# First loads, prologue and third projection of a fused attention and expert kernel, reordered

## The chip, the cores and the metric

One Trainium2 chip, all 8 of its cores. Each core works on its own 8 of the 64 sequences and never talks to the others; the weights are repeated. The metric is the device time of the slowest core in microseconds (us), lower is better. Before: 420.04 us, the median of three runs (418.97 to 420.3).

## The reference, cut to what matters

```python
h = einsum(patches(x), W) + b + pos_emb           # 16 image tokens per sequence
h = concatenate([h, txt], axis=1)                 # and 128 text tokens: 144 x 256
n = layernorm(h)
h = h + (n + attention1(n))                       # 16 heads of 16, fc at the end
n = layernorm(h)
h = h + ffn(n)                                    # RMS norm, latent attention with rotary keys, 2 of 8 experts
```

Only the embedding and the start of `attention1` matter here: for each sequence a layer norm (mean, variance, normalised input `xn`), the projections to queries and keys, scores, softmax, weighing by the values and the output projection `fc`.

## The kernel before, in words

The activations lie transposed: 256 features in two tiles (`DT` = 2) of 128 partitions, 144 tokens (`T`) in the columns, sequence after sequence in `h`. All five engines run lists of operations written out by hand, with semaphores between them. Part E is the embedding, A the first attention, R and B the second, M the experts. The order within an engine is the order in the lists of `build`; a wait holds all that comes behind it on that engine.

**Loads.** SyncE issues embedding weights in three pieces, the text of sequence 0 (`load_text(sp, 0)`), `wqk` and `bqk`, then `wv bv half fcw fcb`, the other seven texts, and the four weights of R. ScalarE issues the patches in three pieces, the bias and `e_pos`. GpSimd issues small tables and, later, the three `load_owner` (constant rows of the stacks). `add_position` on VectorE (L124) needs the product, `e_pos` and the first text.

**Norm of sequence n.** GpSimd adds the two feature tiles (`add_tiles`, L609), TensorE multiplies the sum by a matrix of 1/256 (`mean`, L311), VectorE subtracts (`centre`, L458) and squares (`square`, L615; from sequence 3 on GpSimd does it), GpSimd adds the squares (`add_squares`, L621), TensorE again (`var`, L318), ScalarE takes logarithm and exponential (`inv_std`, L555 and L557), VectorE or GpSimd multiplies (`normalise`, L465).

**Projection and stacks.** TensorE projects queries and keys in fp32 (`project_qk`, L330, two halves of four matrix products; each fp32 product is two records in the trace). ScalarE evicts them (`qk_out`, L564) and cuts off a first bf16 part (`first_part`, L572); GpSimd forms what is left (`rest_one`, L633); ScalarE takes the second part (`second_part`, L578), GpSimd the third (`third_part`, L639). SyncE writes the parts to DRAM (`a_spill`, L277) and reads them back as six slots of a stack of 96 partitions (`a_stacks`, L282): the semaphores `c1`, `c2`, `c3` open the writes, `spill0`, `spill1`, `spill2` (landings of the writes) the reads. Three stacks exist (`STAGES`). The read of slot 0 stood before the write of the third part.

**Scores.** `scores` (L368) and `scores_rem` (L377) take four heads at a time (groups 0 to 3, banks 4-5, 0-1, 2-3, 4-5) only for the maxima: VectorE reduces them (`maxima`, L495, L497), splits them in bf16 parts (`split_max`, L506 to L512), TensorE turns them (`turn_max`, L389, L390), ScalarE copies the rows (`max_rows`, L585), VectorE spreads them into the stack (`spread_max`, L519). The scores are then computed a second time, transposed and with the maximum taken off (`scores_t`, L410), and go through the exponential (`exps`, L592). GpSimd copies the last keys of a stack (`copy_keys_rem`, L489).

**Order.** Ahead of the loop three sequences (`FIRST` = 3) are normalised and projected, all into banks 4 and 5, which the first scores use too; so `scores(0, 0)` waits for the eviction of all three. `mean(3)` stands ahead of the first scores and `var(3)` between them. Round s of the loop then computes the transposed scores of s, the plain ones of s + 1, the projection of s + 3 and the norm of s + 4. `B.load_weights` follows stack 2 on SyncE; GpSimd loads B's tables just ahead of the loop.

```python
A.mean(pe, 2)
B.absorb_value(pe)
A.var(pe, 2)
A.project_qk(pe, 2, 0)
A.project_qk(pe, 2, 1)
A.mean(pe, 3)
```

## Time and profile before

| | us |
|---|---|
| median of three runs | 420.04 |
| the profiled execution's own time | 418.99 |
| its span, core 3, the slowest | 417.2 |
| spans of the 8 cores | 415.2 to 417.2 |
| busy: TensorE / VectorE / ScalarE / GpSimd | 362.3 / 243.3 / 226.2 / 163.9 |

The span runs from the first to the last instruction of one core; the execution's time has launch and end around it. All times in the rows are from the span's start, on core 3 unless a group says otherwise. Two mean granted clocks are seen, 1.0 (2.4 GHz) and 0.5 (1.2 GHz). A row of a timeline gives the start, the time until the group's last end, the engine (PE is TensorE, DVE VectorE, ACT ScalarE, POOL GpSimd, SPq and ACTq the issuing of DMAs), the line of the kernel, the operation with what it writes and reads, and in brackets how long the engine stood idle before it and what released it.

### The profile page before, as it was taken

What the parts mean: (1) busy time and instruction counts of PE and PEld (TensorE: products, weight loads), DVE (VectorE), ACT (ScalarE), POOL (GpSimd) and SP (SyncE); (2) the same over time, 40 slices, a digit from 0 to 9 for tenths busy, and PEclk for the clock granted to TensorE, in tenths of its full rate; (3) what the DMA queues carried; (4) which work ended last, traced back from release to release, by engine and by line L of the source; (5) the groups of instructions that cost most, each with busy time, mean ns of one, the idle gap of its engine ahead of it and who ended that gap; (6) DMA issues with size and microseconds to landing.
All of it is one profiled execution on the core that took longest, in us unless ns stands there. A gap on an engine that the chain in (4) does not pass through costs nothing.

```text
span 417.2 us, 9937 instructions; the slowest of 8 cores (415.2 to 417.2 us)
## 1 busy us (share of the span) xinstructions
PE 362.3 (87%) x3776; PEld 310.0 (74%) x3776; DVE 243.3 (58%) x679; ACT 226.2 (54%) x513; POOL 163.9 (39%) x193
## 2 busy tenths in 40 slices
PE   4477589888898788999999899998799999999996
PEld 4465467676675567878787778776678989998996
DVE  5163679888888828456575757563642443544433
ACT  1154166768756645567676767676554453343331
POOL 2255345565433516251715242433402633442331
PEclk9596599999999789999999999999989999999999
DMA  7968855644550222434333332313000000100101
GB/s 174 302 145 175 159 165 131 134 109 89 111 133 0 51 66 61 97 108 121 78 120 81 113 85 70 90 26 96 19 2 2 2 0 2 38 2 0 39 1 38
DMA packets 22527, 33.73 MB, mean 81 GB/s; under 512 B 5916, under 2 KB 14012, under 8 KB 22480
## 3 DMA queue, kind: packets, MB, share of 16 engines
q1 hardware_dynamic: 20896, 31.84, 30.0%
q0 software_dynamic: 864, 0.85, 1.6%
q8 instruction: 30, 0.49, 0.5%
q10 hardware_dynamic: 720, 0.41, 0.5%
q14 instruction: 17, 0.14, 0.1%
HBM read 18.54 MB, written 5.90 MB: 59 GB/s over the span
## 4 chain that ended last, share of the span: by engine, by line
PE 41%; issue 17%; DVE 14%; ACT 12%; POOL 12%; DMA 2%; ACTq 0%; POOLq 0%; DVEq 0%
PE psum L1433 10%; PE psum L1458 5%; PE psum L996 3%; DMA e_pos<-in_pos 2%; POOL b_roped_lo L1221 2%; PE psum L450 2%; ACT b_stack_b L1160 2%; PE psum L330 2%; DVE m_up L1476 1%; POOL a_rest L633 1%; POOL b_x L1210 1%; PE psum L875 1%; PE psum L968 1%; POOL a_part L639 1%; ACT b_rz L1191 1%
## 5 line engine op out<-in xcount | busy, mean ns | idle before, releaser
L1433 PE MATMUL psum<-m_xn,m_up 128*128 128x384 f32 x324 | 61.5, 339 | 0.0
L1433 PEld LDWEIGHTS psum<-m_xn,m_up 128*128 128x128 f32 x324 | 56.2, 188 | 0.9 <-issue 0.6
L1629 POOL TENSOR_TENSOR m_hidden<-m_hidden,m_hidden 128x384 fp32r<-128x384 f32 x26 | 26.9, 1034 | 57.8 <-ACT m_hidden L1608 57.8
L1608 ACT ACTIVATE m_hidden<-m_hidden 128x384 fp32r<-128x384 f32 x26 | 13.6, 525 | 46.8 <-DVE m_hidden L1544 41.0
L1541 DVE TENSOR_TENSOR m_gated<-psum,m_silu 128x384 f32<-128x384 f32 x23 | 12.8, 558 | 40.2 <-PE psum L1433 25.8
L1215 POOL TENSOR_TENSOR b_with_cos<-b_raw,b_rope_cos 128x720 f32<-128x720 f32 x8 | 13.7, 1714 | 56.2 <-ACT b_raw L1142 56.2
L1458 PE MATMUL psum<-m_hidden,m_down 128*128 128x384 f32 x156 | 31.2, 336 | 0.0
L592 ACT ACTIVATE a_prob<-psum 128x576 f32<-128x576 f32 x32 | 20.8, 649 | 14.6 <-PE psum L420 14.2
L330 PE MATMUL psum<-a_xn,a_wqk 128*128 128x144 f32 x128 | 22.9, 336 | 5.4 <-DVE a_xn L465 3.1
L1458 PEld LDWEIGHTS psum<-m_hidden,m_down 128*128 128x128 f32 x156 | 27.5, 188 | 0.0
L495 DVE TENSOR_REDUCE a_nmax<-psum 128x4 f32<-128x576 f32 x32 | 24.1, 754 | 3.7 <-PE psum L377 3.1
L330 PEld LDWEIGHTS psum<-a_xn,a_wqk 128*128 128x128 f32 x128 | 20.1, 225 | 7.0 <-issue 4.6
L1232 POOL TENSOR_TENSOR b_ot<-b_ouz,b_rz 128x576 f32<-128x576 f32 x8 | 14.7, 1843 | 26.1 <-ACT b_rz L1193 26.1
L1176 ACT ACTIVATE b_prob<-psum 128x512 f32<-128x512 f32 x32 | 18.9, 591 | 9.2 <-PE psum L944 9.2
L1069 DVE TENSOR_REDUCE b_nmax<-psum 128x4 f32<-128x512 f32 x32 | 21.2, 681 | 2.2 <-PE psum L904 2.1
L875 PE MATMUL psum<-b_xr,b_wq_rope 128*128 128x144 f32 x128 | 17.8, 292 | 2.6 <-DVE b_xr L1031 2.1
L633 POOL TENSOR_TENSOR a_rest<-a_qk,a_part 128x288 f32<-128x288 f32 x16 | 11.8, 738 | 20.8 <-ACT a_part L572 20.8
L1160 ACT ACTIVATE b_stack_b<-b_stacks 128x512 bf16<-128x512 f32 x32 | 18.2, 616 | 2.2 <-DMA b_stacks<-b_roped_lo 2.2
L939 PE MATMUL psum<-b_stacks,b_roped_hi 128*128 128x512 f32 x32 | 19.3, 603 | 0.0
L875 PEld LDWEIGHTS psum<-b_xr,b_wq_rope 128*128 128x128 f32 x128 | 16.1, 190 | 3.9 <-DVE b_xr L1031 3.2
L858 PE MATMUL psum<-b_xr,b_wq_nope 128*128 128x144 f32 x128 | 17.5, 290 | 1.2 <-ACT a_probrem L593 0.8
L1601 ACT ACTIVATE m_silu<-psum 128x384 f32<-128x384 f32 x27 | 13.1, 486 | 9.9 <-PE psum L1433 9.8
(249 smaller groups left out, 1002.0 us busy)
## 6 DMA issues: line engine op xcount, KB each, us to landing
a_stacks<-a_spill SPq DMA_DIRECT2D x48, 144.0 KB, 3.8
a_spill<-a_part SPq DMA_DIRECT2D x32, 144.0 KB, 2.8
b_stacks<-b_nope SPq DMA_DIRECT2D x64, 72.0 KB, 2.0
b_stacks<-b_roped_hi SPq DMA_DIRECT2D x32, 72.0 KB, 2.0
b_stacks<-b_roped_lo SPq DMA_DIRECT2D x32, 72.0 KB, 2.1
m_raw_up<-in_up SPq DMA_DIRECT2D x4, 512.0 KB, 4.5
m_raw_down<-in_down SPq DMA_DIRECT2D x4, 256.0 KB, 4.5
h<-in_txt SPq DMA_DIRECT2D x2, 448.0 KB, 7.3
```

The costliest lines, as they stand in the source:

```text
L330: mm = pe.matmul(ps[:, qk_bank(n, which), t * T:(t + 1) * T], wqk[:, k, 2 * which + t, :], xn[n % STAGES][:, k, :], start=(k == 0), stop=( ...
L495: dve.tensor_reduce(nmax[:, 0, HPG * g:HPG * g + HPG].rearrange("p (b j) -> p b j", b=2), two_heads(b).rearrange("p b (j k) -> p b j k", j ...
L592: act.activation(prob[g % 2][:].rearrange("p (b j) q -> p b (j q)", b=2), two_heads(b), ACT.Exp, scale=HD1 ** -0.5)
L858: mm = pe.matmul(ps[:, first_bank(n) + g // 2, (g % 2) * T:(g % 2 + 1) * T], wq_nope[:, k, g, :], xr[:, k, :], start=(k == 0), stop=(k == ...
L875: mm = pe.matmul(ps[:, first_bank(n) + g // 3, (g % 3) * T:(g % 3 + 1) * T], w, xr[:, k, :], start=(k == 0), stop=(k == DT - 1))
L939: pe.matmul(b, roped_hi[p][:, GROUPS, 0:P], q, start=False, stop=False)
L1069: dve.tensor_reduce(nmax[:, HPG * G:HPG * G + HPG], ps[:, G % 2, :].rearrange("p (m k) -> p m k", m=HPG), AX.X, ALU.max, negate=True).then ...
L1160: act.activation(stack_b[:, own, :], places(p)[:, own, 0:P].bitcast(F32), ACT.Copy).then_inc(sem["cast"], 1)
L1176: act.activation(prob_of(s, G)[:], ps[:, 4 + G % 2, :].rearrange("p (m q) -> p m q", m=HPG), ACT.Exp, scale=0.125).then_inc(sem["exp"], 1)
L1433: mm = pe.matmul(gu[b][w][:, 0:width], up_parts[a][:, i, k, w, :], xn_parts[p][x][:, k, :], start=(j == 0 and k == 0), stop=(j == 2 and k ...
L1458: mm = pe.matmul(y[t][:, 0:width], down_parts[a][:, i, t * P:(t + 1) * P], hidden_parts[b][x][:], start=(i == 0 and j == 0), stop=(i == AL ...
L1629: pool.tensor_tensor(hidden_parts[b][1][:], hidden[b][:], hidden_parts[b][0][:].bitcast(F32), ALU.subtract).then_inc(sem["lo"], 1)
```

## The change

- **First loads.** `load_qk_weights` waits until the second pieces of embedding weights and patches have landed. The text is loaded in three lots: sequence 0, sequences 1 and 2 (now ahead of `wv`), sequences 3 to 7; the last lot and `fcw`, `fcb` form `load_late`, which SyncE issues right behind stack 0, ahead of stack 1. `add_tiles(3)` on GpSimd and the first `fc` wait for it. `load_owner` waits for the first `xn`.
- **Norm.** For sequences 0 to 2 TensorE adds the two tiles itself, by two products into one bank, in `mean` and in `var`; GpSimd's `add_tiles` and `add_squares` stay for sequences 3 to 7.
- **Stack 0.** The third part's write is issued ahead of the first read.
- **Third projection.** Sequence 2 is projected into banks 0 and 1, after the first maxima are turned, its second half behind `scores(0, 3)`; `mean(3)` and `var(3)` follow, the latter right ahead of the loop. The evictions and parts of sequence 2 move behind accordingly, its last second part and its third parts into round 0.

```diff
@@ -218,7 +218,7 @@
     def qk_bank(n, which):
-        return (4 if n < FIRST else 0) + which
+        return (4 if n < FIRST - 1 else 0) + which
@@ -240,17 +240,25 @@
     def load_text(sp, i):
-        own = slice(0, 1) if i == 0 else slice(1, seqs)
+        own = (slice(0, 1), slice(1, FIRST), slice(FIRST, seqs))[i]
+        landed = (embed_sem["small"], sem["text1"], sem["late"])[i]
         for d in range(DT):
-            sp.dma_start(h[:, d, own, IMG_TOK:], dram["txt"][:, d, own]).then_inc(embed_sem["small"] if i == 0 else sem["text1"], 16)
+            sp.dma_start(h[:, d, own, IMG_TOK:], dram["txt"][:, d, own]).then_inc(landed, 16)
     def load_weights(sp):
-        for dst, name in ((wv, "wv"), (bv, "bv"), (half, "half"), (fcw, "fcw"), (fcb, "fcb")):
+        for dst, name in ((wv, "wv"), (bv, "bv"), (half, "half")):
             sp.dma_start(dst[:], dram[name]).then_inc(sem["weights"], 16)
+    def load_late(sp):
+
+        load_text(sp, 2)
+        for dst, name in ((fcw, "fcw"), (fcb, "fcb")):
+            sp.dma_start(dst[:], dram[name]).then_inc(sem["late"], 16)
+
     def load_qk_weights(sp):
+        sp.wait_ge(embed_sem["weights1"], 32)
         for dst, name in ((wqk, "wqk"), (bqk, "bqk")):
@@ -262,6 +270,8 @@
     def load_owner(pool, i):
+        if i == 0:
+            pool.wait_ge(sem["xn"], 1)
         pool.dma_start(blocks(i)[SPLIT * HD1:, :, 1], dram["owner"]).then_inc(sem["owner"], 16)
@@ -292,10 +302,14 @@
...
+        if n == 0:
+            sp.wait_ge(sem["c3"], 2 * n + 2)
+            write(2, 2)
         need_all(sp, (sem["spill0"], 32 * (n + 1)), (sem["st"], GROUPS * (n + 1 - STAGES)))
         read(0, 0, 0)
-        sp.wait_ge(sem["c3"], 2 * n + 2)
-        write(2, 2)
+        if n > 0:
+            sp.wait_ge(sem["c3"], 2 * n + 2)
+            write(2, 2)
         sp.wait_ge(sem["spill1"], 16 * (n + 1))
@@ -306,23 +320,40 @@
     def mean(pe, n):
-        pe.wait_ge(sem["xs"], n + 1)
         need(pe, sem["lnv"], n)
-        pe.matmul(ps[:, STAT_BANK, 0:T], ones_avg[:], xs[:], start=True, stop=True).then_inc(sem["mean"], 1)
+        if n >= FIRST:
+            pe.wait_ge(sem["xs"], n + 1 - FIRST)
+            pe.matmul(ps[:, STAT_BANK, 0:T], ones_avg[:], xs[:], start=True, stop=True).then_inc(sem["mean"], 1)
+            return
+        if n == 0:
+            pe.wait_ge(embed_sem["embedded"], 1)
+        elif n == 1:
+            pe.wait_ge(sem["text1"], 16 * DT)
+        for d in range(DT):
+            mm = pe.matmul(ps[:, STAT_BANK, 0:T], ones_avg[:], h[:, d, n, :], start=(d == 0), stop=(d == DT - 1))
+        mm.then_inc(sem["mean"], 1)
     def var(pe, n):
-        pe.wait_ge(sem["sqs"], n + 1)
         pe.wait_ge(sem["xc"], n + 1)
-        need(pe, sem["h1"], n - FIRST - 1)
-        pe.matmul(ps[:, STAT_BANK, 0:T], ones_avg[:], sqs[:], start=True, stop=True).then_inc(sem["var"], 1)
+        if n >= FIRST:
+            pe.wait_ge(sem["sqs"], n + 1 - FIRST)
+            need(pe, sem["h1"], n - FIRST - 1)
+            pe.matmul(ps[:, STAT_BANK, 0:T], ones_avg[:], sqs[:], start=True, stop=True).then_inc(sem["var"], 1)
+            return
+        pe.wait_ge(sem["sq"], n + 1)
+        for d in range(DT):
+            mm = pe.matmul(ps[:, STAT_BANK, 0:T], ones_avg[:], sq[:, d, :], start=(d == 0), stop=(d == DT - 1))
+        mm.then_inc(sem["var"], 1)
     def project_qk(pe, n, which):
...
             pe.wait_ge(sem["xn"], n + 1)
-        if n < FIRST:
+        if n < FIRST - 1:
             need(pe, sem["qk"], 2 * (n - 1) + which + 1)
+        elif n < FIRST:
+            pe.wait_ge(sem["max"], 2)
         else:
@@ -351,7 +382,7 @@
...
             if s == 0:
-                pe.wait_ge(sem["qk"], 2 * FIRST)
+                pe.wait_ge(sem["qk"], 2 * (FIRST - 1))
             else:
@@ -395,7 +426,7 @@
...
         if g == 0:
-            if 0 < s <= seqs - FIRST:
+            if s <= seqs - FIRST:
                 pe.wait_ge(sem["qk"], 2 * (s + FIRST))
@@ -440,6 +471,8 @@
     def fc(pe, s, stats, n_stats):
         pe.wait_ge(sem["ot"], s + 1)
+        if s == 0:
+            pe.wait_ge(sem["late"], LATE)
         need(pe, sem["h1"], s)
@@ -601,17 +634,18 @@
     def add_tiles(pool, n):
-        if n == 0:
-            pool.wait_ge(embed_sem["embedded"], 1)
-        elif n == 1:
-            pool.wait_ge(sem["text1"], 16 * DT)
+        if n == FIRST:
+            pool.wait_ge(sem["late"], LATE)
         need(pool, sem["mean"], n)
...
     def square(engine, n):
         engine.wait_ge(sem["xc"], n + 1)
-        need(engine, sem["sqs"], n)
+        if n <= FIRST:
+            need(engine, sem["var"], n)
+        else:
+            need(engine, sem["sqs"], n - FIRST)
         engine.tensor_tensor(sq[:], xc[:], xc[:], ALU.mult).then_inc(sem["sq"], 1)
@@ -660,7 +694,7 @@
...
-    W_QK, WEIGHTS, TABLES, CONST = 16 * 2, 16 * 5, 16 * 4, 2
+    W_QK, WEIGHTS, LATE, TABLES, CONST = 16 * 2, 16 * 3, 16 * (DT + 2), 16 * 4, 2
@@ -1863,11 +1897,13 @@
...
                 A.load_qk_weights(sp)
+                A.load_text(sp, 1)
                 A.load_weights(sp)
-                A.load_text(sp, 1)
                 R.load(sp)
...
                     A.stack(sp, s)
+                    if s == 0:
+                        A.load_late(sp)
                     if s == 2:
@@ -1910,9 +1946,6 @@
...
                 A.var(pe, 2)
-                A.project_qk(pe, 2, 0)
-                A.project_qk(pe, 2, 1)
-                A.mean(pe, 3)
                 pe.wait_ge(a_sem["tables"], A.TABLES)
@@ -1921,11 +1954,14 @@
...
                 A.scores_rem(pe, 0, 2)
-                A.var(pe, 3)
                 A.turn_max(pe, 0, 0)
+                A.project_qk(pe, 2, 0)
                 A.scores(pe, 0, 3)
                 A.scores_rem(pe, 0, 3)
+                A.project_qk(pe, 2, 1)
+                A.mean(pe, 3)
                 A.turn_max(pe, 0, 1)
+                A.var(pe, 3)
                 for s in range(seqs):
@@ -2086,7 +2122,6 @@
...
                 A.normalise(dve, 2)
-                A.centre(dve, 3)
                 A.maxima(dve, 0, 0)
@@ -2095,6 +2130,7 @@
...
                 A.split_max(dve, 0, 1)
+                A.centre(dve, 3)
                 A.spread_max(dve, 0, 2)
@@ -2212,7 +2248,7 @@
...
                 act.wait_ge(a_sem["w_qk"], A.W_QK)
-                for n in range(3):
+                for n in range(2):
                     for which in range(2):
@@ -2221,11 +2257,16 @@
...
                 A.max_rows(act, 0, 0)
+                for which in range(2):
+                    A.qk_out(act, 2, which)
+                    A.first_part(act, 2, which)
+                A.second_part(act, 2, 0)
                 A.max_rows(act, 0, 1)
+                A.inv_std(act, 3)
                 for s in range(seqs):
...
                     A.exps(act, s, 0)
-                    if s > 0 and u < seqs:
+                    if u < seqs:
                         A.second_part(act, u, 1)
@@ -2329,37 +2370,26 @@
...
             def _(pool):
                 A.load_tables(pool)
-                A.add_tiles(pool, 0)
-                A.add_squares(pool, 0)
-                A.add_tiles(pool, 1)
                 for i in range(A.STAGES):
                     A.load_owner(pool, i)
-                A.rest_one(pool, 0, 0)
-                A.rest_one(pool, 0, 1)
-                A.add_squares(pool, 1)
-                A.third_part(pool, 0, 0)
-                A.third_part(pool, 0, 1)
-                A.add_tiles(pool, 2)
-                A.rest_one(pool, 1, 0)
-                A.rest_one(pool, 1, 1)
-                A.add_squares(pool, 2)
-                A.third_part(pool, 1, 0)
-                A.third_part(pool, 1, 1)
+                for n in range(2):
+                    A.rest_one(pool, n, 0)
+                    A.rest_one(pool, n, 1)
+                    A.third_part(pool, n, 0)
+                    A.third_part(pool, n, 1)
                 A.add_tiles(pool, 3)
+                A.copy_keys_rem(pool, 0)
                 A.rest_one(pool, 2, 0)
                 A.rest_one(pool, 2, 1)
+                A.add_norm(pool, 0, 0)
                 A.square(pool, 3)
                 A.add_squares(pool, 3)
-                A.copy_keys_rem(pool, 0)
-                A.third_part(pool, 2, 0)
-                A.third_part(pool, 2, 1)
-                A.add_norm(pool, 0, 0)
                 A.normalise(pool, 3)
...
                     n, u, m, k, b, p = s + 1, s + 2, s + 3, s + 4, s + 4 - seqs, s % 2
-                    if s > 0 and u < seqs:
+                    if u < seqs:
                         A.third_part(pool, u, 0)
...
                     if s > 0:
```

## Rows read from the trace of the kernel before

**Rows 1.** TensorE's timeline, core 3: start us, us, engine, line, operation [idle before <-releaser].

```profile
47.21 0.64 PE L410 MATMUL psum<-a_stacks 128*128 128x144 bf16 x4
47.65 0.69 PE L368 MATMUL psum<-a_stacks 96*128 96x144 bf16 x4
...
61.29 0.41 PE L410 MATMUL psum<-a_stacks 128*128 128x144 bf16 x4
...
74.16 0.41 PE L410 MATMUL psum<-a_stacks 128*128 128x144 bf16 x4
```

**Rows 2.** The same timeline, up to the first scores.

```profile
4.68 4.96 PE L115 MATMUL psum<-e_patches,e_weights 128*128 128x128 f32 x24 [4.68 <-DMA e_weights<-in_tok_w]
...
17.38 4.18 PE L330 MATMUL psum<-a_xn,a_wqk 128*128 128x144 f32 x16 [1.47 <-DVE a_xn L465]
...
38.16 0.64 PE L368 MATMUL psum<-a_stacks 96*128 96x144 bf16 x4 [0.35 <-ACT a_qk L564]
```

**Rows 3.** Timeline of VectorE and GpSimd of core 3, start of the kernel.

```profile
11.32 0.61 DVE L124 SCALAR_TENSOR_TENSOR h<-psum,e_bias,e_pos 128x128 f32<-128x128 f32 x2 [3.99 <-DMA e_pos<-in_pos]
13.49 0.46 DVE L458 TENSOR_TENSOR a_xc<-h,psum 128x288 f32<-128x288 f32 x1 [1.56 <-PE psum L311]
...
12.01 0.48 POOL L609 TENSOR_TENSOR a_xs<-h 128x144 f32<-128x144 f32 x1 [8.44 <-DVE h L124]
```

**Rows 4.** Timeline of TensorE of core 0.

```profile
6.94 3.74 PE L115 MATMUL psum<-e_patches,e_weights 128*128 128x128 f32 x16 [0.21 <-DMA e_weights<-in_tok_w]
```

**Rows 5.** DMA issues from 0 to 60 us: KB each, median us to landing.

```profile
a_wqk<-in_wqk SPq DMA_DIRECT2D x1, 512.0 KB, 8.2
```

**Rows 6.** Timelines of ScalarE and GpSimd, core 3, parts of the first sequence.

```profile
23.63 0.44 ACT L578 ACTIVATE a_part<-a_rest 128x288 bf16<-128x288 f32 x1 [0.58 <-POOL a_rest L633]
...
20.95 0.73 POOL L633 TENSOR_TENSOR a_rest<-a_qk,a_part 128x288 f32<-128x288 f32 x1 [1.27 <-ACT a_part L572]
...
24.01 1.42 POOL L639 TENSOR_TENSOR a_part<-a_rest,a_part 128x288 bf16<-128x288 f32 x2
```

**Rows 7.** Timeline of SyncE's queue, core 3.

```profile
22.75 1.86 SPq L277 DMA_DIRECT2D a_spill<-a_part  x3
...
26.35 0.92 SPq L277 DMA_DIRECT2D a_spill<-a_part  x1
28.37 2.18 SPq L282 DMA_DIRECT2D a_stacks<-a_spill  x5
...
36.72 3.20 SPq L282 DMA_DIRECT2D a_stacks<-a_spill  x5
```

**Rows 8.** Page, part 6: DMA issues of the whole run.

```profile
a_spill<-a_part SPq DMA_DIRECT2D x32, 144.0 KB, 2.8
```

**Rows 9.** DMA issues of 30 to 30.5 and of 36.7 to 40 us.

```profile
a_stacks<-a_spill SPq DMA_DIRECT2D x2, 144.0 KB, 5.1
...
a_stacks<-a_spill SPq DMA_DIRECT2D x5, 144.0 KB, 3.7
```

**Rows 10.** Windows of core 3: us, busy by engine, clock, DMA share, GB/s.

```profile
16.00:22.00 6.00, 4.62 (x22) 4.39 (x25) 0.46 (x1) 2.20 (x7) 2.66 (x5) 0.51 0.99 271
...
33.00:38.00 5.00, 4.69 (x18) 4.34 (x18) 0.22 (x2) 1.73 (x5) 0.73 (x1) 0.50 0.65 157
```

**Rows 11.** VectorE's timeline, core 3: the first sequence's maxima.

```profile
39.09 0.76 DVE L495 TENSOR_REDUCE a_nmax<-psum 128x4 f32<-128x576 f32 x1 [0.79 <-PE psum L377]
...
40.98 1.99 DVE L506 TENSOR_TENSOR a_nmax<-a_nmax_rem,a_quadrant 128x8 f32<-128x8 f32 x1
...
46.41 0.17 DVE L506 TENSOR_TENSOR a_nmax<-a_nmax_rem,a_quadrant 128x8 f32<-128x8 f32 x1
```

**Rows 12.** Groups by line, 16 to 45 us: xcount | busy, mean ns.

```profile
L621 POOL TENSOR_TENSOR a_sqs<-a_sq 128x144 f32<-128x144 f32 x3 | 1.5, 488 | 0.1
...
L627 POOL TENSOR_TENSOR a_res<-h,a_xn 128x288 f32<-128x288 f32 x1 | 0.8, 782 | 0.0
...
L615 POOL TENSOR_TENSOR a_sq<-a_xc 128x288 f32<-128x288 f32 x1 | 0.7, 664 | 0.0
```

More of the change, by code:

```diff
@@ L676, in attention1 @@
         out_even, out_odd, sums, residual, max_rows, inv_std)
-    stage.square = square
+    stage.square, stage.load_late = square, load_late
     stage.copy_keys_rem, stage.spread_max = copy_keys_rem, spread_max
@@ L1810 @@
     "e": "weights0 weights1 weights2 small product embedded ",
-    "a": "nm3 krem rows ou_even ou_odd w_qk owner weights tables const text1 xs mean xc sq sqs var lnv rstd xn res q qk c1 r1 c2 c3 spill0 "
+    "a": "nm3 krem rows ou_even ou_odd w_qk owner weights tables const text1 late xs mean xc sq sqs var lnv rstd xn res q qk c1 r1 c2 c3 spill0 "
          "spill1 spill2 stack0 stack1 stack2 v vout s max nm1 nm2 nmt nt st exp pv z lnz rz ot fc h1 ",
```

## The prediction

> **What bounds it now.** I read the page's engine slices first: TensorE is the busiest engine for most of the span, but its digits are lowest in the first eighth, its clock row drops there more than once, and the DMA row is at its fullest. The change touches only that part, so I went on to the timelines. In steady state the first attention starts one sequence every 74.16 - 61.29 = 12.87 us, while the first of these rounds took 61.29 - 47.21 = 14.08 [rows 1]. These rounds don't depend on when they begin, so whatever the prologue gains or loses should reach the end almost whole. I take the first transposed scores (47.21, called T below) as the end of the prologue.
>
> Back from T: the first scores start at 38.16, and what released them is ScalarE's eviction of the third projection, since both use the same banks [rows 2]. The first stack was ready before. SyncE issued its last five reads from 28.37 to 30.55 [rows 7]; the last took 5.1 us [rows 9], so it landed at about 35.3. So 38.16 - 35.3 = 2.9 us is lost behind the projection, and T follows 47.21 - 38.16 = 9.05 after the scores. Further back, VectorE adds the positions at 11.32, when the DMA of `e_pos` lets it [rows 3], though core 3's product ended at 4.68 + 4.96 = 9.64 [rows 2].
>
> **The first loads.** The wqk load now waits for the second pair of embedding loads, so `e_pos` has less beside it. At best VectorE starts right behind the product: 11.32 - 9.64 = 1.7 us earlier. On core 0 the product ended at 6.94 + 3.74 = 10.68 [rows 4], which leaves 0.6. At worst nothing is gained. I take 1.0, between the two products, and keep 0 and 1.7. In this trace the small ACT load landed only at 11.32, behind everything. A rule fits: the Trainium skill, DMA: Bandwidth & Descriptors, Queues, rings and completion order, says that each DMA engine takes turns between the queues with work. wqk itself: issued at about 6.9 (when the second pair let TensorE go on [rows 4]) and, with the 8.2 us of before [rows 5], there at 15.1, against a first projection at about 16.3. Everything on SyncE's queue behind that wait (texts 1 and 2, wv, bv, half, the absorbed weights) starts later, but 640 KB of text and 256 KB of fcw have left that part, 3.4 us of transfer at 271 GB/s [rows 10], so none should be late. `load_owner` goes out after xn(0), some 2 us sooner than before: free.
>
> **TensorE adds the tiles.** Mean 0 loses GpSimd's 0.48 and a handover, in all the 13.49 - 11.93 = 1.56 from the embedding to `centre` shrinks by about 0.6 [rows 3] and grows by two more passes; a pass costs 4.18 / 16 = 0.26 [rows 2], so 0.5. The variance is alike. Net 0.1 for both, 0.7 if TensorE were at full clock. So xn(0) is 1.1 earlier, between 0.1 and 2.4.
>
> **First stack.** GpSimd no longer runs `add_squares(1)` (0.49 [rows 12]) before the third parts: the second still waits for ScalarE's second part at 24.07 and can end at 24.07 + 0.73 instead of 25.43 [rows 6], 0.6 more. And the third part's write goes out at once instead of at 26.35, behind a read that waits for a landing [rows 7]. What opens reads 2 to 4 is the landing of the second part's write: issued 24.07, landed 28.37, 4.3 us. The write is now issued at 24.07 - 1.1 = 22.97. With the owner load gone from beside it I give it the 2.8 of the whole run's median [rows 8], not 4.3: landed 25.8 (27.3 at worst). From there to the whole stack it was 35.3 - 28.37 = 6.9: so S, the new landing, is 32.7. The lead is 35.3 - 32.7 = 2.6 us; with the best front (2.4) it is 3.9, with the worst (0.1) and 4.3 us for the write 0.1.
>
> **From S to T.** Now the scores wait only for the stack, but the third projection stands inside the chain:
> - scores to maxima 0.93, to the first split 40.98 - 39.09 = 1.89 [rows 2, 11];
> - split, turning, next operation: 47.21 - 46.41 = 0.80 [rows 1, 11];
> - projection 2, first half, 8 of the 16 passes of 4.18: 2.09 [rows 2]; scores 3: 0.8 (0.44 for the four main ones [rows 1], as much for the rest);
> - second half, eviction, first part, up to GpSimd's rest: 20.95 - 17.38 = 3.57 [rows 2, 6];
> - on GpSimd rest 0.73, `add_norm` 0.78, `square` 0.66, `add_squares` 0.49 and 0.3 of handovers: 2.96 [rows 6, 12];
> - var 3, two passes, which now stands right ahead of the loop: 0.55.
>
> Sum 13.6, at the half clock (1.2 GHz) that 33 to 38 us show [rows 10]. The gain is the lead of S, plus the 2.9 us of waiting, minus 13.6 - 9.05 = 4.55: **lead - 1.65**. With 2.6 that is 0.95 us, T at 46.3.
>
> In the sum the first split costs nothing extra. Before, this tiny operation took 1.99 us at 40.98, while GpSimd computed, and 0.17 at 46.41, when GpSimd was idle [rows 11]. Now GpSimd should stand at `add_tiles(3)`, waiting for the late loads. The Trainium skill, GPSIMD Engine Reference, Key points, says that GpSimd shares its SBUF interfaces with VectorE and that the two contend. By that rule, if the late loads end just before the split, 1.8 us come back and the sum turns to -0.9.
>
> **Late loads.** They are issued behind stack 0's reads and carry 896 KB: 3.4 us, landed at about 36.1. `add_tiles(3)`, `copy_keys_rem(0)` and the rests queue behind that wait, but rest (2,0) has nothing to do before about 40, so 3.9 us of slack. Stack 1's writes stand behind them in SyncE's queue. Before, stack 1 landed at 39.5 + 3.7 = 43.2 [rows 7, 9], 7.9 after stack 0; now 32.7 + 3.4 + 7.9 = 44.0, against a need at 46.3 + 0.44. Covered, with 2.7 us left. It caps the whole gain at 47.65 - 44.0 = 3.6. GpSimd's third parts of stack 2 and ScalarE's second one move into the first round, and its B tables go behind as before: stack 2 lands some 4 us later than it did but is first read a round later, and B's weights, five rounds ahead of use, only follow it. I price both at nothing; if stack 2 were late the second round would pay.
>
> **The rivals.**
> 1. *Full clock in the third projection.* From the turning on TensorE has about 6 us of unbroken work. If it were at 2.4 GHz for that, the 16 passes (4.18) and the scores between (0.8) would take half: 2.5 us less, gain 3.4, 416.6; if the clock rises only for the second half, 1.0, gain 2.0, 418.1. Against: it stands idle ahead of S, and in the old kernel the third projection, which followed such a gap, ran at half clock all through 33 to 38 us [rows 10]. A gain above 1.26 also comes if the spill writes speed up further. Chance 0.38.
> 2. *The third projection costs more than the stack's lead: slower.* Place: TensorE between the first turned maxima and var(3). It decides at a lead of 0.4 us or, with GpSimd at work beside the split, at 2.2. Price: core 0's product (front 0.6 + 0.1) and a write of 4.3 us give a lead of 0.7 and a loss of 0.95, 421.0; with the 1.8 us of the split 2.75, 422.8. For: on the cores with the late product most of the front gain isn't there. Against: the owner load does leave the spill's side. Chance 0.13.
> 3. *Stack 1 is late behind the late loads.* At the 157 GB/s of 33 to 38 us [rows 10] the 896 KB take 5.8 and stack 1 lands at 46.4: it just meets the need. It takes away rival 1's gain and leaves the forecast's. Chance 0.05, within 0.3%.
>
> **How the numbers follow.** A measurement of this kernel tells 0.3%, 1.26 us, from no change. The profiled execution took 418.99 us, with 417.2 of span; the median 420.04 stands 1.05 above it, and I subtract from the median: 420.04 - 0.95 = 419.1. My forecast case, a gain that stays between -1.26 and 1.26, has 0.44 and is the likeliest; with rival 3 that makes 0.49 for the same. Faster 0.38, slower 0.13. Range: up to 3 us of gain, which leaves out the last of rival 1, and down to a loss of 1.1, where rival 2 begins: 417.0 to 421.1.
>
> **What would show it.** VectorE's position add at about 10.3, xn(0) at about 15.7; the first scores released by a DMA of `a_stacks` at 32.7, not by `a_qk`; the first split at 0.17 us; projection 2 in two halves with passes of 0.26; var(3) waiting for GpSimd's `a_sqs`; T near 46.3, the next rounds 12.87 apart. Wrong would be: scores at 34 or later, the first split near 2 us, stack 1's scores waiting for a DMA, or a second round longer than before.

## The result and the profile after

The changed kernel takes 422.97 us (median of seven runs), the kernel before in the same seven rounds 419.33. The ratio is 1.0085, 95% interval 1.0061 to 1.0110: about 3.6 us slower, where 419.1 was forecast and 417.0 to 421.1 was the range. One run of 448.51, with one half of the chip at a clock of 0.8, is left out of the ratio. The kernel before took 420.5 to 420.7 in all later rounds, and against that 422.97 is 0.5% more: the size of the loss lies between 0.5 and 0.9%, its sign is clear. The profiled execution took 424.65 us, against 418.99.

The spans of the cores:

```profile
core 0: 422.8 us, clock 0.952
core 1: 418.7 us, clock 0.955
...
core 3: 417.8 us, clock 0.955
...
core 6: 415.0 us, clock 0.967
```

Before, the cores lay between 415.2 and 417.2. Now they spread over 7.8 us, and in this execution core 0 alone sets the time. So core 3, the core of the prediction, shows whether its sums were right, and core 0 shows what was lost.

TensorE's timeline of core 3 (columns as in [rows 1]):

```profile
33.44 0.64 PE L399 MATMUL psum<-a_stacks 96*128 96x144 bf16 x4 [5.14 <-DMA a_stacks<-a_spill]
...
37.11 0.29 PE L420 MATMUL psum<-ident,a_nmax_parts 128*128 128x128 bf16 x1 [1.12 <-DVE a_nmax_parts L545]
...
37.26 2.27 PE L361 MATMUL psum<-a_xn,a_wqk 128*128 128x144 f32 x8
39.32 0.69 PE L399 MATMUL psum<-a_stacks 96*128 96x144 bf16 x4
...
40.18 2.29 PE L361 MATMUL psum<-a_xn,a_wqk 128*128 128x144 f32 x8
...
46.66 0.82 PE L342 MATMUL psum<-a_sqs,ones_avg 128*128 128x144 f32 x2 [3.59 <-POOL a_sqs L655]
47.27 0.69 PE L441 MATMUL psum<-a_stacks 128*128 128x144 bf16 x4
...
63.02 0.42 PE L399 MATMUL psum<-a_stacks 96*128 96x144 bf16 x4 [2.25 <-DMA a_stacks<-a_spill]
```

The first scores are released by the stack and no longer by an eviction, 4.7 us sooner than before [rows 2]. The third projection runs in two halves of 8 passes at half clock (granted clock 0.50 from 38 to 42 us). `var` of sequence 3 waits 3.59 us for GpSimd, and T comes at 47.27, where it was 47.21 [rows 1]. All this is the prologue as it was described, with nothing gained. The last line isn't in the prediction: the scores of round 1 wait 2.25 us for a stack.

On core 0 that wait is twice as long (TensorE's waits of 44 to 95 us: in all, times, longest):

```profile
PE psum L399 <- DMA a_stacks<-a_spill: 4.5, 1, 4.5
```

All eight cores wait for stack 2 or 3 in this stretch, by 1.3 to 4.5 us in all (three of them for stack 3 alone); in the kernel before none does.

SyncE's queue and GpSimd's timeline, core 0:

```profile
45.06 6.59 SPq L287 DMA_DIRECT2D a_spill<-a_part  x3
51.70 0.43 SPq L292 DMA_DIRECT2D a_stacks<-a_spill  x1
53.55 0.32 SPq L287 DMA_DIRECT2D a_spill<-a_part  x1
55.65 5.80 SPq L292 DMA_DIRECT2D a_stacks<-a_spill  x5
```

```profile
50.95 0.61 POOL L825 DMA_DIRECT2D b_masks<-in_masks  x1
51.55 0.53 POOL L827 DMA_DIRECT2D b_onehot<-in_onehot  x1
52.10 1.43 POOL L673 TENSOR_TENSOR a_part<-a_rest,a_part 128x288 bf16<-128x288 f32 x2
```

The writes of stack 2 stretch over 6.59 us, because ScalarE's last second part now stands behind the first exponentials. GpSimd issues B's two tables in the middle of it and casts the third parts only behind them. The chain of waits of core 0 runs through exactly these pieces (start, us, what):

```profile
51.55 0.53 POOL b_onehot L827
52.08 0.02 issue
52.10 1.44 POOL a_part L673 x2
...
53.55 5.80 DMA a_spill<-a_part
...
59.72 6.90 DMA a_stacks<-a_spill
66.62 0.04 issue
66.66 0.66 PE psum L399 x4
```

A write of 144 KB takes 5.80 us here and a read of as much 6.90, where the median write of the run before took 2.8 [rows 8]. But that median is not these writes'. In the kernel before, too, the third part's write stood beside the two tables, issued at 44.29 and 44.89 on core 3:

```profile
40.03 1.35 SPq L277 DMA_DIRECT2D a_spill<-a_part  x3
...
44.43 0.42 SPq L277 DMA_DIRECT2D a_spill<-a_part  x1
44.89 3.77 SPq L282 DMA_DIRECT2D a_stacks<-a_spill  x5
```

There the third part's write took 5.5 us on the mean of the cores, and the last second part's, earlier and beside the reads of stack 1, 4.1; in the change it is 5.3 and 3.9. What is new is when they are issued, the second part's and the third's: 9.2 and 7.2 us later. Stack 2 lands at 63.2 on the mean, where it was 56.3, and the first scores that read it stood at about 60.8 before.

### The profile page after: what moved, and what is told of

Same layout as the page of the kernel before. It is cut to its first block, busy times and chain, and to the rows that moved or that the text cites. A ratio compares the mean times of both kernels' runs of the same rounds, so it can differ in the third digit from the quotient of the medians.

```text
span 422.8 us, 9954 instructions; the slowest of 8 cores (415.0 to 422.8 us)
## 1 busy us (share of the span) xinstructions
PE 365.5 (86%) x3788; PEld 312.6 (74%) x3788; DVE 241.7 (57%) x679; ACT 226.0 (53%) x513; POOL 161.8 (38%) x187
## 3 DMA queue, kind: packets, MB, share of 16 engines
q1 hardware_dynamic: 20928, 31.84, 30.5%
## 4 chain that ended last, share of the span: by engine, by line
PE 39%; issue 16%; DVE 14%; ACT 13%; POOL 9%; DMA 5%; SPq 2%; ACTq 0%; POOLq 0%; DVEq 0%
PE psum L1467 10%; PE psum L1492 5%; PE psum L1030 3%; PE psum L361 2%; SPq L838 2%; ACT b_stack_b L1194 2%; PE psum L483 2%; POOL b_roped_lo L1255 2%; DMA e_patches<-in_patches 2%; DMA a_stacks<-a_spill 2%; DVE m_up L1510 1%; DMA a_spill<-a_part 1%; ACT b_rz L1225 1%; POOL a_part L673 1%; POOL b_x L1244 1%
## 5 line engine op out<-in xcount | busy, mean ns | idle before, releaser
L1642 ACT ACTIVATE m_hidden<-m_hidden 128x384 fp32r<-128x384 f32 x26 | 13.7, 525 | 46.8 <-DVE m_hidden L1578 41.0
L1575 DVE TENSOR_TENSOR m_gated<-psum,m_silu 128x384 f32<-128x384 f32 x23 | 12.8, 558 | 40.2 <-PE psum L1467 25.8
L1249 POOL TENSOR_TENSOR b_with_cos<-b_raw,b_rope_cos 128x720 f32<-128x720 f32 x8 | 13.7, 1714 | 57.0 <-ACT b_raw L1176 57.0
L1492 PE MATMUL psum<-m_hidden,m_down 128*128 128x384 f32 x156 | 31.2, 336 | 0.0
L399 PE MATMUL psum<-a_stacks 96*128 96x144 bf16 x128 | 15.1, 246 | 9.6 <-DMA a_stacks<-a_spill 9.6
```

What stands on the lines that cost most here:

```text
L1492: mm = pe.matmul(y[t][:, 0:width], down_parts[a][:, i, t * P:(t + 1) * P], hidden_parts[b][x][:], start=(i == 0 and j == 0), stop=(i == AL ...
```

## The experiments

The table gives means over the eight cores of one profiled execution each, worked out from the cores' timelines: S is the start of the first scores, T that of the first transposed ones, T3 that of round 3, "end" the last instruction. The column "spans" is the mean over the cores in all executions that count in the ratio (the kernel before: those of the later rounds); its standard error is 0.1 to 0.25 us, for e7 0.6. The ratio is to the kernel before in the same rounds, with its interval, and goes by the slowest core.

| kernel | S | T | T3 | end | T3 to end | spans | ratio |
|---|---|---|---|---|---|---|---|
| before | 37.7 | 46.4 | 86.3 | 416.1 | 329.8 | 416.5 | 1 |
| the change | 34.0 | 47.7 | 89.4 | 418.3 | 328.9 | 418.0 | 1.0085 [1.0061, 1.0110] |
| e1 parts early | 34.3 | 48.0 | 87.6 | 417.2 | 329.6 | 417.1 | 1.0001 [0.9973, 1.0030] |
| e2 tables late | 34.5 | 48.0 | 87.8 | 417.7 | 330.0 | 417.5 | 1.0006 [0.9984, 1.0029] |
| e3 both | 34.4 | 48.1 | 87.7 | 417.5 | 329.9 | 417.7 | 1.0026 [1.0003, 1.0048] |
| e4 projection back | 38.7 | 47.8 | 87.2 | 416.9 | 329.7 | 417.1 | 1.0014 [0.9989, 1.0039] |
| e5 loads only | 38.8 | 47.6 | 87.2 | 416.8 | 329.5 | 417.4 | 1.0041 [1.0015, 1.0067] |
| e6 norm only | 37.8 | 46.5 | 85.8 | 415.6 | 329.8 | 415.7 | 0.9972 [0.9942, 1.0001] |
| e7 projection only | 35.9 | 49.2 | 91.7 | 421.9 | 330.1 | 420.6 | 1.0122 [1.0078, 1.0167] |
| e8 norm 3 on TensorE | 34.5 | 45.8 | 85.8 | 415.4 | 329.6 | 415.3 | 0.9990 [0.9967, 1.0013] |
| g1 norm, split first | 37.8 | 45.4 | 85.2 | 414.7 | 329.6 | 414.4 | 0.9941 [0.9909, 0.9974] |
| g2 split first | 37.8 | 45.4 | 85.5 | 415.0 | 329.5 | 415.3 | 0.9998 [0.9974, 1.0022] |
| g3 late before stack 0 | 36.2 | 46.8 | 86.6 | 416.2 | 329.6 | 416.7 | 1.0025 [1.0008, 1.0042] |
| g4 combined | 37.8 | 45.4 | 85.0 | 414.8 | 329.9 | 414.9 | 0.9967 [0.9942, 0.9992] |

From T3 to the end it is 329.6 us within half a microsecond (328.9 for the change, whose cores have drifted apart). So the prologue does reach the end whole, but only if it is read at round 3: the first three rounds are part of what it sets. The change was measured only in its own rounds and never beside e1 to g4, so it is compared with them through the kernel before, or by the spans.

### Is the loss stack 2's? Parts early, tables late, both

**e1** puts the parts of sequence 2 back ahead of the loop:

```diff
                 A.second_part(act, 2, 0)
+                A.second_part(act, 2, 1)
                 A.max_rows(act, 0, 1)
...
-                    if u < seqs:
+                    if s > 0 and u < seqs:
                         A.second_part(act, u, 1)
...
                 A.add_squares(pool, 3)
+                A.third_part(pool, 2, 0)
+                A.third_part(pool, 2, 1)
                 A.normalise(pool, 3)
...
-                    if u < seqs:
+                    if s > 0 and u < seqs:
                         A.third_part(pool, u, 0)
```

> The changed kernel, but the last second part and the third parts of sequence 2 stand ahead of the loop again (ScalarE: behind the other second part; GpSimd: behind the squares of sequence 3). Theory (stack 2 is late because its parts were moved into round 0): the write of the second part no longer waits for the first exponentials, stack 2 lands 3 to 5 us earlier (58 to 60 instead of 60.3 to 66.6), no scores of round 1 wait for a DMA of a_stacks, the time falls from 422.97 by 2 to 4 us to about 420. T stays at 46 to 48.7. Rival (the DMA of the B tables and the ring order hold the spill writes whenever they are issued): stack 2 lands after 60 as before, the time stays within 1 us of 423.

**e2** leaves the parts in round 0 and moves the load of B's tables:

```diff
-                B.load_tables(pool)
...
                         A.copy_keys_rem(pool, n)
+                    if s == 1:
+                        B.load_tables(pool)
```

> The changed kernel, but GpSimd issues B's two tables at the end of round 1 instead of ahead of round 0. Theory (parts moved): GpSimd's third parts start 1.2 us earlier, stack 2 gains about 1 us, the time 1 us or less. Rival (the tables' DMAs hold the spill writes of stack 2): the second part's write of stack 2 lands 2.5 us after its issue instead of 4 to 6, stack 2 lands 3 us or more earlier, the time falls by 2 to 3 us.

**e3** does both.

> Both edits. If the parts alone are the cause, the same time as with the parts early; if both hold stack 2, it lands before 57 and the time is the lower of the three, about 419 to 420. In both cases T (47.7 mean over the cores, against 46.4 before) is unchanged, so it doesn't go clearly below the kernel before.

Either edit alone brings the ratio back to 1 (1.0001 and 1.0006); both together bring nothing more (1.0026, its interval overlaps both). The median falls by 1.6 and 1.4 us, less than the 2 to 4 and 2 to 3 that were expected. Stack 2 lands at 60.4 with e1 and 60.0 with e2 on the mean, about 3 us sooner than in the change, and at 57.5 with both. TensorE of core 0 in round 1, with e1:

```profile
62.71 0.42 PE L399 MATMUL psum<-a_stacks 96*128 96x144 bf16 x4 [0.25 <-DMA a_stacks<-a_spill]
```

and with e2, where it waits for no DMA there:

```profile
61.32 0.41 PE L399 MATMUL psum<-a_stacks 96*128 96x144 bf16 x4
```

T itself is no better in any of the three (48.0 or 48.1). The wait for stack 2 therefore needs two things together: the parts in round 0 and the tables in front of them. It is not the whole loss. On the mean of the cores the change lost 1.5 us against before (418.0, 416.5), and the three kernels without that wait still lose 0.6, 0.9 and 1.2. On the slowest core the wait weighs more, since it was 4.5 us on one core and 1.3 on another: the mean of the slowest spans falls from 421.3 to 419.5, 419.8 and 420.4. e2 and e3 also pay at a new place: all eight cores wait 0.4 to 1.6 us for a stack between 86 and 91 us, where e1 waits for none. That may be why e3, which was to be the best of the three, is not; it was not tried. What the tables do to the transfers is seen in the DMA rows of core 0. First the change, 50.5 to 53.9 us in 40 slices (busy share in tenths, GB/s, then the issues):

```profile
DMA  0000000000020000000000976931698999999999
...
a_spill<-a_part SPq DMA_DIRECT2D x2, 144.0 KB, 5.0
b_onehot<-in_onehot POOLq DMA_DIRECT2D x1, 162.0 KB, 7.3
a_stacks<-a_spill SPq DMA_DIRECT2D x1, 144.0 KB, 6.2
```

then e2 from 48.8 to 52.2, the same 40 slices around the same writes:

```profile
DMA  0000000000200000002899951889916498899485
...
a_stacks<-a_spill SPq DMA_DIRECT2D x4, 144.0 KB, 3.5
a_spill<-a_part SPq DMA_DIRECT2D x2, 144.0 KB, 2.2
```

With the tables beside them a write takes 5.0 us in the median instead of 2.2, and the read of slot 0 6.2 instead of 3.5 (the median of four). Over the eight cores the two writes take 3.9 and 5.3 us in the change, 1.8 and 2.8 in e2. In e2 the five reads could begin 1.4 us after the last second part was on its way (51.30 against 49.9), in the change 4.0 us after (55.65 against 51.65). e1 doesn't make the transfers faster: its last reads of stack 2, issued beside the tables, take longer still. But it issues them from 50.17 instead of 55.65, 5.5 us sooner.

### Undo or do one part

**e4**, the change with the third projection back ahead of the scores, in banks 4 and 5 (the parts as in e1):

```diff
-        return (4 if n < FIRST - 1 else 0) + which
+        return (4 if n < FIRST else 0) + which
...
                 A.var(pe, 2)
+                A.project_qk(pe, 2, 0)
+                A.project_qk(pe, 2, 1)
...
                 A.turn_max(pe, 0, 0)
-                A.project_qk(pe, 2, 0)
                 A.scores(pe, 0, 3)
                 A.scores_rem(pe, 0, 3)
-                A.project_qk(pe, 2, 1)
                 A.mean(pe, 3)
```

> The changed kernel with the third projection ahead of the first scores again, in banks 4 and 5; first loads, late loads and TensorE's norm stay, mean(3) and var(3) stay behind the fourth group of scores, the parts of sequence 2 ahead of the loop. Theory (the projection inside the chain costs 4.5 us between S and T and was to be paid by S): the first scores start near 36.5, T near 44, stack 2 no later than 57, time 417 to 418, faster than both. Rival (everything behind stack 0 waits for the late loads' DMA time anyway): stack 1 lands at 45 to 47 as in the changed kernel and holds the scores of round 0; T below 45 but the first scores of round 0 wait for a_stacks, time 419 to 420.

**e5**, the kernel before with the first loads alone (the third lot of text begins at sequence 4, since `add_tiles(3)` stands ahead of the scores there):

```diff
+        own = (slice(0, 1), slice(1, FIRST + 1), slice(FIRST + 1, seqs))[i]
...
+        sp.wait_ge(embed_sem["weights1"], 32)
...
                     A.stack(sp, s)
+                    if s == 0:
+                        A.load_late(sp)
```

> The kernel before with only the first loads changed: wqk waits for the second pieces, texts 1 to 3 ahead of wv, the owner rows behind xn(0), texts 4 to 7 and fcw, fcb behind stack 0. Theory (the front gains 0.5 to 1 us, and writes of stack 1 then queue behind the late loads): position add at 10.5 instead of 11.2, xn(0) 0.6 earlier; but ScalarE's first part of sequence 2 waits for stack 1's first writes, so the first scores stay near 37.5 to 38.5; time within 1 us of before (420 to 421). Rival (the loads were what held the prologue): T falls by 1 us or more, time 0.3% lower.

e4's theory fails: it gave S near 36.5, T near 44 and a time of 417 to 418, and e4 has 38.7, 47.8 and 422.07. e5's holds in its mechanism, with S and time a little above what it gave. S doesn't come back to 37.7 in e4, nor does it stay there in e5: it is 38.7 and 38.8. ScalarE of core 4 in e4, and of core 0 in e5:

```profile
36.67 0.44 ACT L603 ACTIVATE a_part<-a_qk 128x288 bf16<-128x288 f32 x1 [2.72 <-DMA a_spill<-a_part]
```

```profile
38.26 0.44 ACT L584 ACTIVATE a_part<-a_qk 128x288 bf16<-128x288 f32 x1 [3.40 <-DMA a_spill<-a_part]
```

`first_part` of sequence 2 waits until the first writes of stack 1 have landed; before, it waited 0 to 1.3 us there, in e5 1.8 to 4.9. These writes stand behind the late loads. They are issued no later for it (31.2 in e5, 31.0 before, on the mean), but the first takes 5.7 us instead of 4.4. The next eviction stands behind that `first_part` on ScalarE, and the first scores behind the eviction. So the loads alone lose 0.4% in this kernel, 0.9 us on the mean of the cores. In the change itself this wait doesn't show, since its third projection comes later; the late loads are only free beside the other move.

**e6**, the kernel before with the norm alone: `mean` and `var` of sequences 0 to 2 as in the change, without GpSimd's six adds, and `load_owner` behind `xn(0)`.

> The kernel before with only TensorE adding the norm's tiles of sequences 0 to 2 (and the owner rows behind xn(0)). Theory: xn(0) 0.1 to 0.2 earlier, var(1) and var(2) 1 to 2 us earlier because GpSimd's hops are gone, the third projection starts 1.5 to 2 us earlier and with it the first scores (36 instead of 37.7) and T; time 0.3 to 0.5% lower than before, about 419. Rival (the passes cost what the hops gave back): T and time unchanged.

**e7**, the kernel before with the move of the third projection alone, in the change's order on all engines.

> The kernel before with only the third projection moved, with the order of the change on every engine. Theory: the first scores start at stack 0's landing, about 35.5, T 13.6 later, 49 (46.4 before); stack 2's parts in round 0 make it land after 60 and scores of round 1 or 2 wait for it on most cores; time 1 to 1.5% above before, 425 to 427. Rival (the move costs nothing by itself, the changed kernel loses by its late loads): T 46 to 47, time within 1 us of before.

The norm part is no loss (0.9972, the interval just reaches 1), and on the mean of the cores it gains 0.8 us. Its theory fails all the same: T was to come 1.5 to 2 us earlier and is where it was. In the profiled execution round 0 takes 0.7 us less, but that is no clean measure: two cores of before needed 15.5 us for it, with a granted clock of 0.50 until 53 and 55 us, where core 3, at 1.00 from 53 us, took 14.1. The projection part is the whole loss and more: 1.0122. Core 3 in e7, TensorE:

```profile
49.48 0.85 PE L318 MATMUL psum<-a_sqs,ones_avg 128*128 128x144 f32 x2 [3.80 <-POOL a_sqs L623]
50.13 0.69 PE L412 MATMUL psum<-a_stacks 128*128 128x144 bf16 x4
```

T comes 2.8 us late on the mean, and all eight cores wait for stack 2 or 3, by 1.3 to 3.1 us, most of it for stack 3. Here there are no late loads, so they aren't what makes the stacks late.

**e8**, e1 with the norm of sequence 3 made by TensorE and its square by VectorE, so that nothing of GpSimd's stands in the chain to `var(3)`:

```diff
                 A.centre(dve, 3)
+                A.square(dve, 3)
...
-                A.add_tiles(pool, 3)
                 A.copy_keys_rem(pool, 0)
...
-                A.square(pool, 3)
-                A.add_squares(pool, 3)
```

> The changed kernel with the parts of sequence 2 ahead of the loop, and sequence 3's tiles added by TensorE and squared by VectorE too, so that var(3) no longer waits for GpSimd's rest, add_norm, square and add_squares. Theory (that GpSimd chain, 3.6 us of TensorE's idle time, sets T): T follows the first scores by 11 to 11.5 instead of 13.65, time 1.5 to 2 us below the kernel with the parts early, 0.3 to 0.5% below before, unless stack 1 (landed 44.5 to 47.7) holds the scores of round 0, which then shows as a DMA wait of a_stacks there. Rival (T is held by something else): no change against the parts early, 421.4.

S to T falls from 13.65 to 11.3 and T to 45.8: the chain over GpSimd was what made the moved projection dear. The mean span falls to 415.3, 1.2 us below before. The time is 0.9990, no different from before, and misses the 0.3 to 0.5% of the theory: six cores still wait for stacks in the first three rounds, by 1.8 to 3.4 us, two of them for stack 1 in round 0.

**g3**, e8 with the late loads ahead of stack 0:

```diff
                 R.load(sp)
+                A.load_late(sp)
                 for s in range(seqs):
                     A.stack(sp, s)
-                    if s == 0:
-                        A.load_late(sp)
```

> The version in which TensorE makes the norm of sequence 3 too, with the late loads (texts 3 to 7 and the output projection's weights and bias) issued ahead of stack 0 instead of behind it. Theory, issued behind stack 0 they hold up the first writes of stack 1, from which ScalarE's first part of sequence 2 suffers, but the projections then stand behind the scores anyway: first scores at 35 to 36 instead of 34.5, stack 1 landed 1 to 1.5 us sooner, time within 0.3 per cent of that version (ratio to before 0.996 to 1.002). Rival, the late loads behind stack 0 cost 1 us or more of the path: ratio 0.995 or 0.996.

S is 1.6 us later (36.2), T 1.0 later, the ratio 1.0025, 0.35% above e8 with intervals that just overlap, and the mean span is 1.4 us longer. SyncE of core 3 begins stack 0's reads at 26.64; in the change it did at 23.63:

```profile
26.64 2.91 SPq L292 DMA_DIRECT2D a_stacks<-a_spill  x6
```

```profile
23.63 4.27 SPq L292 DMA_DIRECT2D a_stacks<-a_spill  x6
```

Behind stack 0 is the better place for them. The theory's upper end of 1.002 is missed by little, and on the side away from the rival.

### The first split, and a faster version

The prediction took from two rows of before [rows 11] that GpSimd's casts slow VectorE's smallest operation. Here both engines are seen beside each other, in e6 on core 4:

```profile
40.00 2.28 DVE L523 TENSOR_TENSOR a_nmax<-a_nmax_rem,a_quadrant 128x8 f32<-128x8 f32 x1
```

```profile
40.10 1.41 POOL L655 TENSOR_TENSOR a_part<-a_rest,a_part 128x288 bf16<-128x288 f32 x2
41.48 0.79 POOL L643 TENSOR_TENSOR a_res<-h,a_xn 128x288 f32<-128x288 f32 x1
42.43 0.79 POOL L482 TENSOR_TENSOR a_xn<-a_xc,a_rstd 128x288 f32<-128x288 f32 x1 [0.17 <-POOL a_res L643]
```

The split ends at 42.28, just when GpSimd's unbroken row of operations ends (41.48 + 0.79 = 42.27). On five cores of before and six of e6 it takes 2.0 to 2.3 us and ends 0.02 to 0.03 us after that row: it isn't slowed, it waits for the gap. On the other cores it took 0.17, except core 1 of before: 0.56, ending with the first cast, though the second followed without a pause. What makes that difference is open. **g1** lets GpSimd wait for the split instead:

```diff
+                pool.wait_ge(a_sem["nm3"], 1)
                 A.third_part(pool, 2, 0)
                 A.third_part(pool, 2, 1)
```

> This is the norm part of the change alone (ratio to before 0.9972 [0.9942, 1.0001] when it ran by itself) and, added to it, GpSimd waits for VectorE's first split of a score tile before it casts the third parts of sequence 2. Theory, GpSimd at work on its casts slows VectorE's small split of the scores: the first split takes 0.17 us instead of 1.99, the stretch from the first scores to the first reduction of a maximum is 3.5 us instead of 5.4, the first transposed scores come at 44.7 instead of 46.5 on the mean of the cores, and the time is 0.2 to 0.5 per cent below that of the norm part alone, a ratio to before of 0.993 to 0.995. Rival A, the long split has another cause: it stays at 1.8 to 2.0 us and the ratio stays at 0.997. Rival B, the third parts that start later hold up the writes of stack 2: the scores of round 1 wait for its reads by 1 to 2 us, and the ratio is 0.997 to 1.000.

**g2** is the kernel before with this wait alone.

> The kernel before with the one wait alone: GpSimd casts the third parts of sequence 2 only behind VectorE's first split. Theory, GpSimd's casts slow the split: 0.17 us instead of 1.99, first transposed scores at 44.8 instead of 46.4, ratio 0.995 to 0.997. Rival, the split's time isn't GpSimd's or the microseconds are given back in a wait for stack 2: ratio 0.999 to 1.001.

**g4** is g1 with loads that stand ahead only: wqk's wait, texts 1 to 3 ahead of `wv`, and texts 4 to 7 with `fcw` and `fcb` behind R's weights, ahead of stack 0.

> The norm part, GpSimd's wait for the first split, and of the change's loads those that stand ahead: the projection's first weights wait for the second pieces of the texts, texts 1 to 3 stand ahead of the third weights, and texts 4 to 7 with the output projection's weights and bias stand behind the masks, ahead of stack 0 and not behind it. Theory, the projections begin 0.5 us sooner (10.7 instead of 11.2) and the first transposed scores come at 44.2: ratio to before 0.991 to 0.994. Rival, the texts of the third projection's sequences now come late or the output weights hold up stack 0: first scores at 38 to 39, ratio 0.996 to 0.999.

g1 on core 4, VectorE and GpSimd:

```profile
39.32 0.17 DVE L523 TENSOR_TENSOR a_nmax<-a_nmax_rem,a_quadrant 128x8 f32<-128x8 f32 x1
...
40.94 1.44 DVE L536 COPY a_stacks<-a_nt 32x576 bf16<-32x576 bf16 x2 [0.15 <-ACT a_nt L602]
```

```profile
39.98 1.42 POOL L655 TENSOR_TENSOR a_part<-a_rest,a_part 128x288 bf16<-128x288 f32 x2 [0.82 <-DVE a_nmax_parts L529]
41.36 0.86 POOL L643 TENSOR_TENSOR a_res<-h,a_xn 128x288 f32<-128x288 f32 x1
```

The split takes 0.17 on all eight cores, and the turning of the maxima follows the first scores by 3.3 us instead of 5.4. T comes at 45.4, not at the 44.7 that the theory gave: the two copies that spread the maxima now meet GpSimd's casts and take 1.44 us (in e6 0.53), and end 0.16 us after GpSimd's row of work. So 1.1 us of the 2.1 are kept in T. g1 is the fastest kernel of this study, 418.59 us against 420.71 of before, 0.9941 with an interval clear of 1, as its theory had it. g2's T is the same, but its time is 0.9998, where the theory gave 0.995 to 0.997, and in its profiled execution the slowest core (417.5) is no better than that of before (417.2). On the mean of the cores the wait is worth 1.2 us alone (415.3) and 1.3 on top of the norm (414.4 against e6's 415.7); in the time of the slowest core it isn't shown to be a gain by itself, and g1's interval overlaps e6's. Rival B of g1 can be ruled out, no core of g1 waits for a stack in the first rounds. g4 is a gain on before (0.9967) but not on g1; it was to reach 0.991 to 0.994 with T at 44.2, T is g1's 45.4, and its first loads bring nothing.

The Trainium skill, SBUF — State Buffer, Who interferes with whom, says that VectorE and GpSimd take a shared pair of ports as a lock for a whole instruction, and that a VectorE instruction with two SBUF inputs contends with a GpSimd one that reads SBUF. The split has two such inputs, and these traces agree that the two contend: 2.28 us against 0.17. The wait went on over three GpSimd instructions in a row, and on core 1 of before over one.

## Why the prediction was wrong

**The step that failed:** "stack 2 lands some 4 us later than it did but is first read a round later [...] I price both at nothing". Core 0 had its last read land at 66.62, and the need was 62.14 (66.66 less the wait of 4.52). Each other core lost 1.3 to 3.1 us by stack 2 or 3. The 4 us had no working: measured, stack 2 lands 6.9 us later on the mean and 7.6 on core 3 (62.97 against 55.34). And the slack was not counted: before, stack 2 was there some 4.5 us ahead of its first read on the mean. The sentence priced the moved parts by place and not by queue: ScalarE's last second part stood behind the first exponentials, the third parts behind the two table loads on GpSimd, the reads behind SyncE's wait for a second part's write. The tables beside the writes make them about twice as long (5.3 us against e2's 2.8 for the third part), but the third part's took as long before, when there was time for it. e1 and e2 show it, each by removing one of the two conditions. "If stack 2 were late the second round would pay" named the right sign of it, without a chance or a price.

**The lead of the first stack** was mis-sized. It was put at 2.6 us. On core 3 the stack landed at 33.2 against 35.3, 2.2, and the scores began 0.25 later, which the sum had left out; over the cores the mean lead is some 1.6. The front was better than said: the position add at 10.23 (10.3 predicted), `xn(0)` at 14.92 on core 3 (15.7), on the mean 1.2 us sooner (1.1). What didn't come was the saving in the spill, put at 1.5 (2.6 less 1.1): of core 3's 2.2 us `xn(0)` has 1.9 (14.92 against some 16.8), of the mean's 1.6 it has 1.2. SyncE did issue the last reads 2.6 us sooner (27.91 against 30.55 [rows 7]), but the last of them took 5.7 us, beside 896 KB of late loads, where the last of before took 5.1 [rows 9]; that the late loads lengthened it is argued from their place, not shown. In g3 they had all landed by 27.2, and the last read still took as long as in the change.

**S to T** was right: 13.6 predicted, 13.83 on core 3 and 13.7 on the mean. Its parts hold too: projection halves of 2.27 and 2.29 (2.09), the first split short (0.17 to 0.47), `var(3)` waiting for `a_sqs`. The half clock stayed on six cores, with a granted clock of 0.50 from 33 to 42 us. On cores 2 and 6 it rose in the second half, which took 1.55 and 1.49 us: rival 1's smaller case, on too few cores to show.

**The baseline** was core 3's, 9.05 from S to T and 2.9 behind the projection; the means of the cores are 8.6 and some 2.4. With a lead of 1.6 the sum is 1.6 + 2.4 - (13.7 - 8.6) = -1.1, a loss, and T is 1.3 later on the mean; the rest is the 0.25 from landing to scores. The two errors weigh the same: the predicted lead of 2.6 with the mean's baseline gives 2.6 + 2.4 - (13.6 - 8.6) = 0.0. On core 3 T moved by 0.06. So the prologue's forecast gain of 0.95 became a loss of about that size. That is rival 2's mechanism and place, but from a larger lead (1.6, not 0.7) against a dearer chain, and without the split's 1.8 us, so that its price of 422.8 lies by the measured 422.97 is chance. It isn't what took the time out of the range: with most of the wait for stacks gone, e1 has T 1.6 and T3 1.3 us later than before, its mean span is 0.6 longer, and its time is 1.0001 with 0.3% to either side, in which a microsecond can hide. What lies between e1 and the change is the failed step's: 1.6 us by the medians, 3.5 by the ratios to the kernel before, which differ by round.

**What held:** the late loads didn't delay stack 1 past its need (rival 3 didn't occur), rounds without a DMA wait stay 12.8 to 12.9 us, and the prologue's loss reaches the end.

## What to carry to other kernels

When a step is moved over the border of a loop, read the queue of every engine that carries a piece of it, from its new place up to the first use, with the transfers of others beside it: here the parts' writes were issued 7 to 9 us later, beside two table loads of 266 KB that make small spills take twice as long, and a slack of some 4.5 us became a wait. Take a baseline from all cores and not from one: core 3's 9.05 and 2.9 us were larger than the mean's 8.6 and 2.4, and that alone takes 0.95 us from the sum. Read the mean span of the cores beside the slowest one's: e8 and g2 gained 1.2 us on it that their times don't show, in e8 because the waits for stacks fall unevenly. And look for tiny operations of VectorE that are long only beside GpSimd: the wait put on GpSimd, together with the norm on TensorE, was worth 0.6%.

## What the runs showed of the hardware

- After the last second part's write of stack 2 was issued (by 51.65 on core 0) the DMA row stays at zero until about 52.4, with B's tables just issued on GpSimd's queue; then both queues move. The write needs 4.3 us, in e2 without the tables 1.7. In the kernel before, ahead of the tables but beside the reads of stack 1, the same write took 3.3 to 5.5. The Trainium skill, DMA: Bandwidth & Descriptors, Queues, rings and completion order, says that a DMA engine takes turns between the queues that have work for it. That fits the doubled latency of the busy stretch; the pause ahead of it is some 0.7 us, in e2 some 0.4, and what holds the transfers there was not tried and stays open.
- VectorE's contention with GpSimd is passed on: freed of the split, the spreading copies paid 0.9 us of it on core 4.
- In the changed kernel the first groups of scores run at half clock, 0.66 us for four products, right after TensorE stood idle for 5.14 us. Before, right behind the third projection, the second group took 0.42 on core 4, where the granted clock was 1.00 from 39 us on. So the idle wait for the stack also gave away 0.24 us a group, though most of it lies beside VectorE's maxima.
